# Gated cross-attention and routed FFN: the first norm ahead of the mask, the first k tile by VectorE, the last round as a program of its own, and the first expert tile's padding written at a fixed place

## The chip, the cores and the metric

One core of a Trainium2 chip. The metric is the device time of one launch in microseconds (us). The kernel before takes 773.65 us (median of 3 runs, 771.97 to 775.14).

## The reference

Inputs: x of 8 batches x 512 rows x 256 columns in float32, a context of the same shape, a mask that is the same for every query row, two scalar gates. Cut to what matters:

```python
q = layernorm(x) @ wq.T + bq;  k = ctx @ wk.T + bk;  v = ctx @ wv.T + bv      # 16 heads of 16
scores = where(mask == 0, -1e9, q . k / 4)
x = x + tanh(g_xattn) * (softmax(scores) @ v @ wo.T + bo)
z = layernorm(x)
comb = the two largest of softmax(z @ router_w + router_b)                    # 8 experts
for e in range(8):
    output += comb[:, e] * (gelu(z @ up[e].T) @ down[e].T)                    # 1024 hidden columns
x = x + tanh(g_ffn) * output
```

The mask leaves at most 64 keys visible, and the kernel finds this out at run time; then only those keys are used ("few" in the names below).

## The kernel before, in words

**Start.** SyncE (SP) issues loads in the order fixed constants, mask, x of batch 0, the gates, the four weights, six small constants. VectorE (DVE) makes the mask in bf16 (L1280), then the statistics and the Newton steps of the first layer norm (L1284, L1285), and only then goes on with what PE has counted of the mask: seen keys, their ranks, the picked indices, `ctx_i` (L1317). PE waits for that index before anything else. Then DVE scales wo and bo by the gate and takes the low parts of all four weights (L1326); each matrix is kept as a high and a low part in float32r, and a product takes three matmuls (helper at L760). Every engine then branches to the few-key program (`both`, L286).

**Prologue of the few-key program.** Four transposes of x per half, projection to q, transposes of the gathered context rows, projection to k. The keys go into `KD4`, a block-diagonal tile of 8 heads x 64 keys: it was zeroed by GpSimd (POOL), and `few_keys` on SP (L418 to L424) copies 8 head blocks of `kb` into it and 2 blocks of `ct` into `ctv`, 10 DMAs behind `k_in`, which PE waits for at its first score. Then 8 scores of 3 matmuls each, whose maxima DVE takes (L1565), the values, and the transposed maxima.

**Rounds.** `rounds` (L310) runs `few_body` for b = 0 to 7 (2 to 6 in a loop) and then `few_tail`. Round b has the softmax and the attention of batch b, the projections and scores of b + 1, the second norm and router of b - 1, and GpSimd's scatter of b - 2: 8 indirect DMAs (L1802) that put rows with their weights into `routed`, an array in HBM with one region for each expert. `FEW_ROUND` assigns the eight PSUM banks. In round 7 what belongs to batch 8 is skipped, but the order stays: the high part of OT of batch 7 is ScalarE's (ACT) `attended`, its second half behind `exp_logits(6)`, the low part is GpSimd's (L1851), and the output projection of batch 7, its norm, router and scatter come in `few_tail`, behind rank(6). The first expert's weights are loaded in round 7 and split by ACT (L703) and DVE (L1685) in the tail.

**Experts.** A final count gives the number of 256-row tiles of each expert. GpSimd writes two padding blocks per expert behind its last row, 16 indirect DMAs in the order of the experts (L1866). SP loads the first tile's rows (`xe`, L467) once batch 7 is scattered and the padding of expert 0 is written; all further `xe` and `meta` loads (L476, L479) wait for the padding of all the other experts (`pads_in`, in `expert`, L469). For a tile PE transposes xe, does up(0), up(1), up(2), down(0), up(3), down(1), transposes the xe of the next tile, and does down(2), down(3). DVE multiplies by the token's weight from `meta` (L1741), GpSimd adds two blocks of rows to the output (L1878), and the `meta` of the next tile is loaded only after that.

Of the kernel before, what the change touches and what calls it, by code (L numbers as in the profile page):

```python
# [6 lines left out]
F32 = mybir.dt.float32  # L7
# [37 lines left out]
def in_turn(items):  # L45
# [23 lines left out]
FEW_TAIL = [(("rank", B - 2), 2), (("proj", 0), 0), (("proj", 1), 1), (("x2t", 0), 4), (("x2t", 1), 7), (("logits",), 3), (("rank",), 5)]  # L69
# [11 lines left out]
         "ctx_rows": QT,  # L81
         "max_cols": 2 * P,
# [21 lines left out]
def xattn_moe(nc, t):  # L104
# [3 lines left out]
    with ExitStack() as ctx:  # L108
# [121 lines left out]
        for i in range(2):  # L230
# [18 lines left out]
        names = """gates_in fixed_in mask_in mask_t_in sel_in weights_in const_in wo_in  # L249
            sel_ready weights_hi wo_scaled const_done mask_made seen_counted seen_made ranked picked index_full index_ready  # L250
            flag_done mask_ready gates few_zero few_ready inv_wide wo_ready wo_hi
            x_in ctx_in xres_in guess1 guess2 step1 step2 scale1 scale2 scaled xn_done xres_done hi_done
            neg_done st_full exp_done av_done av_free ot_hi ot_ready x1_done x1_stored xn2_done k_in
            log_in log_exp comb_done slots_done scattered chain_v chain_m zeroed
            counted tiles_done pads_set pads_in w_dma w_hi w_lo w_first pads0_in w_pool x_dma meta_dma
# [54 lines left out]
        def rounds(eng, prologue, body, tail):  # L310
# [14 lines left out]
            body(B - 1, work(B - 1))  # L325
            tail(Work(FEW_TAIL, [start.used[i] + B * used[i] for i in range(8)], work(B - 1)))
# [28 lines left out]
        def _(sp):  # L355
            sp.dma_start(fixed[:, :], t["fixed"]).then_inc(s["fixed_in"], 16)
            sp.dma_start(raw_mask, t["mask"].rearrange("(t p) k -> p t k", p=P)).then_inc(s["mask_in"], 16)
            sp.dma_start(xin[:, :, :], t["x"][0].rearrange("(q p) d -> p q d", p=P)).then_inc(s["x_in"], 16)
            sp.dma_start(gate_x[:, :], t["g_xattn"].unsqueeze(0).to_broadcast([P, 1])).then_inc(s["gates_in"], 16)
            sp.dma_start(gate_f[:, :], t["g_ffn"].unsqueeze(0).to_broadcast([P, 1])).then_inc(s["gates_in"], 16)  # L360
            for n in WEIGHTS:
                sp.dma_start(raw_w[n], t[n].rearrange("(k p) n -> p k n", p=P)).then_inc(s["weights_in"], 16)
# [53 lines left out]

            def few_keys(b):

                col = bass.ds(b * KEYS, KEYS)
                for h in range(8):  # L420
                    r = slice(DH * h, DH * h + DH)
                    sp.dma_start(KD4[r, :, :, h, :].bitcast(F32), kb[r, :, :, col].bitcast(F32)).then_inc(s["k_in"], 16)
                for x_ in range(2):
                    sp.dma_start(ctv[:, :, :, x_ * KEYS:(x_ + 1) * KEYS].bitcast(F32), ct[:, :, :, col].bitcast(F32)).then_inc(s["k_in"], 16)  # L424

            def few_prologue(w):
                load_xres(0)
                load_x(1, 1)
                for m in range(2):
                    sp.wait_ge(free[w.bank(("k", m))], w.before(("k", m)) + 1)  # L430
                sp.wait_ge(s["few_zero"], 1)
                few_keys(0)
                load_x(2, 2)

            def few_body(b, w):
                if has(b, 1):
                    wait_reg(sp, full[w.bank(("st", 1, 3))], w.before(("st", 1, 3)) + 1)
                    few_keys(b + 1)
                    load_x(b + 3, x_row(b, 3))
                else:  # L440
                    sp.wait_ge(s["xn_done"], B + 1)
                    sp.wait_ge(s["x_in"], 16 * (B + 2))
                    load_w(0)
# [6 lines left out]
            def few_tail(w):  # L450
                for i in range(2):
                    sp.wait_ge(free[w.bank(("proj", i))], w.before(("proj", i)) + 1)
                store_x1(B - 1)
# [5 lines left out]
            both(sp, lambda: rounds(sp, few_prologue, few_body, few_tail), lambda: batches(sp, prologue, body, tail))  # L459
# [32 lines left out]
            with sp.Fori(0, E) as e:  # L492
# [4 lines left out]
        def _(act):  # L497
            def normalise(k, x_, dst):
                for q in range(QT):
# [7 lines left out]

            act.wait_ge(s["gates_in"], 32)
            nc.scalar.activation(gate_x[:, :], gate_x[:, :], ACT.Tanh).then_inc(s["gates"], 1)
            nc.scalar.activation(gate_f[:, :], gate_f[:, :], ACT.Tanh).then_inc(s["gates"], 1)  # L510
            normalise1(0)
            act.wait_ge(s["weights_in"], 64)
            for n in WEIGHTS:
                if n == "wo":
                    act.wait_ge(s["wo_scaled"], 1)
                nc.scalar.activation(Wr[n][:, 0, :, :], raw_w[n], ACT.Copy).then_inc(s["weights_hi"], 1)
# [147 lines left out]
            def few_normalise2(n, to):  # L664

                if to is pay:
                    act.wait_ge(s["scattered"], 16 * 8 * n + 16)
                act.wait_ge(s["scaled"], n + 3)
                normalise(1, x1, to).then_inc(s["xn2_done"], 1)
# [6 lines left out]
            def few_body(b, w):  # L676
                few_exps(b, w, 0)
                few_exps(b, w, 1)
                if has(b, 1):
                    split(w, [("xt", 0), ("xt", 1)])  # L680
                copy_num(w, 0)
                if has(b, 1):
                    split(w, [("q", 0), ("q", 1)])
                copy_num(w, 1)
                copy_den(w)
                if has(b, 1):
# [1271 lines left out]
```

## Time and profile before

| | us |
|---|---|
| median of the runs | 773.65 |
| the profiled execution | 779.58 |
| its span | 777.8 |
| PE busy | 656.8 (84%) |
| DVE busy | 404.4 (52%) |
| ACT busy | 349.5 (45%) |
| POOL busy | 241.6 (31%) |
| mean granted TensorE clock | 0.917 |

The engine shares are averages over three stages: the start and prologue (0 to 60 us), the rounds (60 to about 311 us) and the experts (from about 322 us). Of a wait the trace names what came last. A granted clock of 1.00 is 2.4 GHz, 0.50 is 1.2 GHz.

### The profile page before, as it was taken

To read this page: it belongs to the slowest core of one execution; us is meant where nothing else is said; L and a number is where in the kernel's file an instruction comes from. 1 tells how busy PE (TensorE), PEld (TensorE's weight loads), DVE (VectorE), ACT (ScalarE), POOL (GpSimd) and SP (SyncE) were. 2 spreads that over 40 slices of the span, in tenths; PEclk is the share of its full clock that TensorE was granted. 3 is DMA by queue.
4 is the path that set the end of the run, shared out by engine and by line. 5 is a ranking of instruction groups with operands and counts; after the bars stand their busy time and mean duration, and the time that the engine had idled before them with its cause. 6 is when DMAs were issued, how large, how long until landed. Compare 5 with 4: busy or idle time off the path is not lost.

```text
span 777.8 us, 15462 instructions
## 1 busy us (share of the span) xinstructions
PE 656.8 (84%) x5118; PEld 592.6 (76%) x5119; DVE 404.4 (52%) x996; ACT 349.5 (45%) x624; POOL 241.6 (31%) x191
## 2 busy tenths in 40 slices
PE   1648899989989653059999999999999999999993
PEld 0534676666667352059999999999999999999993
DVE  5454688888888536143543545335335335333331
ACT  2216465565555431042643645445445435443441
POOL 2300124535535522751321331321322322322322
PEclk9969999899999755578999999999999999999997
DMA  5210124234236405325353353523525323323322
GB/s 182 81 48 20 49 84 154 59 107 152 69 97 225 142 14 178 114 85 150 43 154 52 42 156 52 147 47 53 147 44 148 55 44 51 45 42 48 50 42 27
DMA packets 75211, 68.09 MB, mean 88 GB/s; under 512 B 28272, under 2 KB 69744, under 8 KB 75184
## 3 DMA queue, kind: packets, MB, share of 16 engines
q1 hardware_dynamic: 52816, 34.11, 15.9%
q0 software_dynamic: 14496, 21.09, 14.7%
q10 hardware_dynamic: 7872, 12.58, 4.8%
q8 instruction: 10, 0.16, 0.1%
q14 instruction: 17, 0.14, 0.1%
HBM read 39.87 MB, written 24.75 MB: 83 GB/s over the span
## 4 chain that ended last, share of the span: by engine, by line
PE 68%; DVE 14%; issue 7%; POOL 4%; ACT 3%; DMA 2%; DVEq 1%; POOLq 0%; SPq 0%; ACTq 0%
PE ps L760 63%; PE ps L822 2%; PE ps L1207 2%; DVE st L1238 2%; POOL routed L1866 2%; POOL routed L1802 2%; DMA xin<-in_x 1%; DVE lg L1436 1%; DVE MX L1565 1%; ACT xn L500 1%; DVE lg L1423 1%; DVE x L1597 1%; ACT prob L635 1%; DVE mv L1241 1%; DVE nw L1255 0%
## 5 line engine op out<-in xcount | busy, mean ns | idle before, releaser
L760 PE MATMUL ps<-dn_r,hr_r 128*128 128x256 f32 x1728 | 224.6, 282 | 0.0
L760 PE MATMUL ps<-xet_r,up_r 128*128 128x256 f32 x1728 | 214.3, 281 | 3.0 <-DVE xet_r L1719 1.6
L760 PEld LDWEIGHTS ps<-dn_r,hr_r 128*128 128x128 f32 x1728 | 211.6, 190 | 0.0
L760 PEld LDWEIGHTS ps<-xet_r,up_r 128*128 128x128 f32 x1728 | 206.9, 190 | 4.8 <-issue 4.8
L1878 POOL DMA_INDIRECT out_rows<-ye,meta x72 | 113.2, 1573 | 313.3 <-DVE ye L1741 285.0
L1731 DVE TENSOR_TENSOR hr_r<-hf,hr_r 128x512 fp32r<-128x512 f32 x144 | 99.6, 692 | 157.2 <-ACT hf L733 157.2
L732 ACT ACTIVATE hr_r<-ps 128x512 fp32r<-128x512 f32 x144 | 86.5, 601 | 193.4 <-PE ps L760 193.4
L733 ACT ACTIVATE hf<-ps 128x512 f32<-128x512 f32 x144 | 86.1, 598 | 0.0
L1802 POOL DMA_INDIRECT routed<-pay,slot_i x56 | 54.6, 976 | 57.1 <-DVEq L1472 42.2
L760 PE MATMUL ps<-KD_r,qb_r 128*128 128x512 f32 x192 | 54.4, 423 | 10.1 <-issue 10.1
L1741 DVE TENSOR_SCALAR ye<-ps,meta 128x256 f32<-128x256 f32 x72 | 31.5, 480 | 59.3 <-PE ps L760 55.1
L760 PEld LDWEIGHTS ps<-KD_r,qb_r 128*128 128x128 f32 x192 | 36.0, 199 | 23.8 <-issue 16.4
L715 ACT ACTIVATE xet_r<-ps 128x512 fp32r<-128x512 f32 x37 | 22.5, 608 | 55.1 <-PE ps L1207 30.4
L1719 DVE TENSOR_TENSOR xet_r<-ps,xet_r 128x512 fp32r<-128x512 f32 x37 | 25.5, 690 | 40.9 <-ACT xet_r L715 40.9
L1565 DVE TENSOR_REDUCE MX<-ps 128x8 f32<-128x512 f32 x64 | 41.1, 678 | 9.1 <-PE ps L760 8.9
L1851 POOL TENSOR_TENSOR OT_r<-att,OT_r 128x512 fp32r<-128x512 f32 x16 | 20.2, 1276 | 65.2 <-ACT OT_r L662 65.2
L1794 POOL TENSOR_TENSOR xres<-xres,gbo_b 128x1024 f32<-128x1024 f32 x8 | 18.8, 2352 | 56.8 <-DMA xres<-in_x 56.6
L635 ACT ACTIVATE prob<-ps 128x512 f32<-128x512 f32 x64 | 32.2, 628 | 7.2 <-PE ps L760 7.2
L760 PEld LDWEIGHTS ps<-wo_r,OT_r 128*128 128x128 f32 x192 | 28.2, 223 | 9.2 <-DVE x L1597 3.5
L760 PE MATMUL ps<-wo_r,OT_r 128*128 128x256 f32 x192 | 31.2, 321 | 4.1 <-DVE x L1597 3.2
L760 PEld LDWEIGHTS ps<-xt_r,wq_r 128*128 128x128 f32 x96 | 19.0, 205 | 14.2 <-issue 6.1
L1207 PE MATMUL ps<-fixed,xe 128*128 128x128 f32 x144 | 22.1, 277 | 8.3 <-DMA xe<-routed 8.3
(171 smaller groups left out, 684.5 us busy)
## 6 DMA issues: line engine op xcount, KB each, us to landing
xe<-routed SPq DMA_DIRECT2D x37, 265.0 KB
up_raw<-in_up ACTq DMA_DIRECT2D x6, 1024.0 KB, 5.7
dn_raw<-in_down ACTq DMA_DIRECT2D x6, 1024.0 KB, 8.3
xin<-in_x SPq DMA_DIRECT2D x10, 512.0 KB, 3.6
xres<-in_x SPq DMA_DIRECT2D x8, 512.0 KB, 5.1
out_rows<-x SPq DMA_DIRECT2D x8, 512.0 KB, 6.1
ctv_r<-ct_r SPq DMA_DIRECT2D x16, 128.0 KB
up_raw<-in_up SPq DMA_DIRECT2D x2, 1024.0 KB, 6.2
```

What stands on the lines that cost most here:

```text
L635: nc.scalar.activation(prob[:, m, p, :], ps[:, w.bank(item), :], ACT.Exp, scale=SCALE).then_inc(free[w.bank(item)], 1)
L715: nc.scalar.activation(xet[:, 0, :, :], ps[:, 5, :].rearrange("p (k n) -> p k n", k=2), ACT.Copy).then_inc(s["xt_hi"], 1)
L732: nc.scalar.activation(hr[:, 0, p, :], bank, ACT.Gelu)
L733: nc.scalar.activation(hf[:, p, :], bank, ACT.Gelu).then_inc(s["act_f"], 1)
L760: return pe.matmul(o, a, b_, start=start, stop=stop, skip_group_check=True)
L1207: ins = pe.transpose(ps[:, 5, k * TILE + h * P:k * TILE + (h + 1) * P], xe[:, h, k * P:(k + 1) * P], ident[:, :])
L1565: v.tensor_reduce(MX[:, q, :].rearrange("p (g r) -> p g r", r=32)[:, :, 2 * m:2 * m + 2], bank.rearrange("p (g x n) -> p g x n", g=4, x=2) ...
L1719: v.tensor_tensor(xet[:, 1, :, :], ps[:, 5, :].rearrange("p (k n) -> p k n", k=2), xet[:, 0, :, :].bitcast(F32), ALU.subtract).then_inc(s[ ...
L1731: v.tensor_tensor(hr[:, 1, p, :], hf[:, p, :], hr[:, 0, p, :].bitcast(F32), ALU.subtract).then_inc(s["h_lo"], 1)
L1741: ins = v.tensor_scalar(ye[:, half, :], ps[:, 3 + half, 0:D], meta[:, half, bass.ds(e + 1, 1)], None, ALU.mult)
L1802: pool.indirect_dma_start(routed, bass.IndirectOffsetOnAxis(ap=slot_i[:, slots, j, q:q + 1], axis=0), src[:, q, :], None).then_inc(s["scat ...
L1878: pool.indirect_dma_start(out, bass.IndirectOffsetOnAxis(ap=meta[:, half, 0:1].bitcast(I32), axis=0), ye[:, half, :], None, compute_op=ALU ...
```

## The change

1. **Start.** SP loads x first, then mask, fixed constants, the four weights (wq and wk counted apart from wv and wo), the gates, the rest. DVE does the norm first, then the mask. ACT scales wo and bo. GpSimd takes the low parts of wv and wo, behind its context gathers; DVE those of wq and wk.
2. **First k tile.** GpSimd no longer zeroes `KD4`; VectorE writes it for batch 0, by multiplying the keys with a 0/1 column for each head. Only `ctv` still comes by 2 DMAs. The later rounds copy as before. In the prologue DVE's queue gets another order too.
3. **Last round and drain.** Round 7 and the tail become `few_last`: both output projections earlier, the low part of OT by DVE, the residual of batch 7 loaded into `xn`, the scatters of batches 5, 6 and 7 in it, and the weight splits spread between routers.
4. **Padding.** `pay_last` holds 256 padding rows (zeros and a spare token number) which GpSimd writes to the first tile's place at the start. The first `xe` load doesn't wait for padding. GpSimd then pads expert 1, waits for that load, and pads 0 and 2 to 7. Expert 0 waits for the padding of 0 and 1 alone, the others for the rest.

```diff
@@ sync
+            sp.dma_start(xin[:, :, :], t["x"][0]...).then_inc(s["x_in"], 16)
+            sp.dma_start(raw_mask, ...).then_inc(s["mask_in"], 16)
             sp.dma_start(fixed[:, :], t["fixed"]).then_inc(s["fixed_in"], 16)
...
-                sp.wait_ge(s["few_zero"], 1)
-                few_keys(0)
+                few_context(0)
                 load_x(2, 2)
...
+            def few_last(w, w_end):
+                sp.wait_ge(s["xn_done"], B + 1)
+                sp.dma_start(xn[:, :, :], t["x"][B - 1]...).then_inc(s["xlast_in"], 16)
+                sp.wait_ge(s["x_in"], 16 * (B + 2))
+                load_w(0)
+                for n, part in enumerate((w, w_end)):
+                    for i in range(2):
+                        sp.wait_ge(free[part.bank(("proj", i))], part.before(("proj", i)) + 1)
+                    store_x1(B - 2 + n)
...
-            sp.wait_ge(s["pads0_in"], 16 * 2)
+            sp.wait_ge(s["first_rows"], 16)
             sp.dma_start(xe[:, :, :], routed[0:TILE, :]...).then_inc(s["x_dma"], 16)
...
-                sp.wait_ge(s["pads_in"], 16 * 2 * (E - 1))
+                if isinstance(e, int):
+                    for name in ("pads0_in", "pads1_in"):
+                        sp.wait_ge(s[name], 16 * 2)
+                else:
+                    sp.wait_ge(s["pads_in"], 16 * 2 * (E - 2))
@@ scalar
+            def few_last(w, w_end):
+                few_exps(B - 1, w, 0)
+                few_exps(B - 1, w, 1)
+                copy_num(w, 0)
+                copy_num(w, 1)
+                copy_den(w)
+                widen(w, 0)
+                widen(w, 1)
+                act.wait_ge(s["scaled"], B + 1)
+                normalise(1, x1, pay_last, range(2))
+                attended(w, 0)
+                attended(w, 1)
+                normalise(1, x1, pay_last, range(2, QT)).then_inc(s["xn2_done"], 1)
+                copy_x2t(w)
+                act.wait_ge(s["w_dma"], 32)
+                for j in range(4):
+                    nc.scalar.activation(w_part(0, 0, j), w_raw(j), ACT.Copy).then_inc(s["w_first"], 1)
+                act.wait_ge(s["scattered"], 16 * 8 * (B - 2) + 16)
+                act.wait_ge(s["scaled"], B + 2)
+                normalise(1, x1, pay, range(1))
+                exp_logits(B - 2)
+                normalise(1, x1, pay, range(1, QT)).then_inc(s["xn2_done"], 1)
+                copy_x2t(w_end)
+                exp_logits(B - 1)
@@ tensor
+            def few_last(w, w_end):
+                few_shifted(w, 0)
+                few_shifted(w, 1)
+                projs(w, B - 2)
+                few_av(w, 0)
+                few_av(w, 1)
+                rank(w, B - 3, ("rank", B - 3))
+                turn_den(w)
+                spread(w, B - 1, 0)
+                spread(w, B - 1, 1)
+                projs(w_end, B - 1)
+                turn_x2(w, B - 2, pay_last)
                 logits(w)
-                rank(w, B - 1)
+                rank(w, B - 2)
+                turn_x2(w_end, B - 1)
+                logits(w_end)
+                rank(w_end, B - 1)
@@ vector, prologue
+                    c(low_keys(slice(0, KEYS)))
+                    for c_ in range(2):
+                        if c_:
+                            c.wait()
+                        v.tensor_tensor(KD4[:, c_, m, :, :], kb[:, c_, m, 0:KEYS]...to_broadcast([P, 8, KEYS]),
+                                        view["heads"].unsqueeze(2).to_broadcast([P, 8, KEYS]), ALU.mult).then_inc(s["k_made"], 1)
+                    low_keys(slice(KEYS, S)).then_inc(free[w.bank(item)], 1)
@@ vector, last round
+                few_residual(w, B - 2, 0)
+                few_residual(w, B - 2, 1)
+                few_stats2(c, w)
+                place(c, w, ("rank", B - 3))
+                invert(w)
+                newton(c, slice(1, 2), s["scaled"])
+                for m in range(2):
+                    attend(w, m)
+                for m in range(2):
+                    dve.wait_ge(s["ot_hi"], 2 * B - 2 + m + 1)
+                    v.tensor_tensor(OT[:, 1, m, :], att[:, m, :], OT[:, 0, m, :].bitcast(F32), ALU.subtract).then_inc(s["ot_ready"], 1)
+                dve.wait_ge(s["xn2_done"], B - 1)
+                for i in range(2):
+                    few_residual(w_end, B - 1, i, xn)
+                few_stats2(c, w_end)
+                newton(c, slice(1, 2), s["scaled"])
+                choose(c, w, B - 2, pay_last)
                 place(c, w, ("rank",), 1)
+                low_first(range(2))
+                choose(c, w_end, B - 1)
+                place(c, w_end)
+                low_first(range(2, 4))
@@ gpsimd
-            g_.tensor_copy(KD4[:, :, :, :, :]..., zeros).then_inc(s["zeroed"], 1)
+            g_.memset(pay_last[:, 0:2, :], 0.0).then_inc(s["zeroed"], 1)
...
+            pool.wait_ge(s["first_made"], 1)
+            pool.dma_start(routed[0:TILE, :]..., pay_last[:, 0:2, :]).then_inc(s["first_rows"], 16)
...
+            def few_last(w, w_end):
+                pool.wait_ge(s["xlast_in"], 16)
+                with_bias(xn)
+                scatter(B - 3)
+                scatter(B - 2, pay_last, 1)
+                scatter(B - 1)
...
-            for e in range(E):
+            for e in (1, 0, *range(2, E)):
+                if e == 0:
+                    pool.wait_ge(s["x_dma"], 16)
                 for h in range(2):
                     pool.indirect_dma_start(routed, ...pad_i[:, h, e:e + 1]..., pads[:, h, :], None)
```

## Rows read from the trace of the kernel before

**Rows 1.** The page's part 2: PE's busy tenths in 40 slices of 19.4 us

```profile
PE   1648899989989653059999999999999999999993
```

**Rows 2.** The chain that ended last, start and prologue: start us, us, what

```profile
1.70 9.14 DMA xin<-in_x
...
15.34 0.17 DVE seen L1291
...
26.57 5.29 PE ps L760 x12
...
39.27 10.13 issue
...
60.24 1.20 PE ps L760 x9
```

**Rows 3.** SP in the prologue, by time: start us, us, engine line op

```profile
40.85 5.37 SPq L422 DMA_DIRECT2D KD_r<-kb_r  x8
46.26 1.40 SPq L424 DMA_DIRECT2D ctv_r<-ct_r  x2
```

**Rows 4.** DVE in the start and prologue, by time

```profile
20.13 0.16 DVE L1317 TENSOR_TENSOR ctx_i<-ps,fixed 128x4 int32<-128x4 f32 x1 [1.17 <-PE ps L760]
...
55.90 2.77 DVE L1565 TENSOR_REDUCE MX<-ps 128x8 f32<-128x512 f32 x4 [0.31 <-PE ps L760]
```

**Rows 5.** DMA issues of 0 to 60 us: KB each, us to landing

```profile
xres<-in_x SPq DMA_DIRECT2D x1, 512.0 KB, 3.4
```

**Rows 6.** Stretches in the prologue: busy PE, PEld, DVE, ACT, POOL; PEclk, DMA, GB/s

```profile
54.00:55.00 1.00, 1.00 (x4) 0.80 (x3) 0.41 (x2) 0.00 (x0) 0.00 (x0) 0.50 0.00 0
55.00:56.00 1.00, 1.00 (x5) 0.77 (x4) 0.69 (x2) 0.00 (x0) 0.00 (x0) 0.80 0.00 0
```

**Rows 7.** The chain from the last output projection to the slots of batch 7

```profile
285.18 5.64 PE ps L760 x29
...
304.68 0.20 DVE lg L1418
...
310.69 0.18 DVE slot_i L1470
```

**Rows 8.** DVE in round 7, by time: the last attention product

```profile
268.60 0.69 DVE L1588 TENSOR_TENSOR att<-num_s,ps 128x512 f32<-128x512 f32 x1 [0.82 <-PE ps L822]
```

**Rows 9.** POOL from round 7 to the padding, by time

```profile
281.51 1.27 POOL L1851 TENSOR_TENSOR OT_r<-att,OT_r 128x512 fp32r<-128x512 f32 x1 [3.45 <-ACT OT_r L662]
...
311.74 0.96 POOL L1802 DMA_INDIRECT routed<-pay_last,slot_i  x1 [13.54 <-DVEq L1472]
...
320.59 0.96 POOL L1802 DMA_INDIRECT routed<-pay_last,slot_i  x1 [0.30 <-issue]
...
323.12 0.96 POOL L1866 DMA_INDIRECT routed<-pads,pad_i  x1 [0.30 <-issue]
...
337.03 1.94 POOL L1866 DMA_INDIRECT routed<-pads,pad_i  x1 [0.30 <-issue]
```

**Rows 10.** PE at the first expert tile, by time

```profile
329.25 1.09 PE L1162 MATMUL ps<-fixed,xe 128*128 128x128 f32 x4 [16.07 <-DMA xe<-routed]
...
350.37 1.11 PE L1207 MATMUL ps<-fixed,xe 128*128 128x128 f32 x4 [8.34 <-DMA xe<-routed]
```

**Rows 11.** The chain that ended last, first two expert tiles

```profile
351.48 13.12 PE ps L760 x96
...
365.03 11.12 PE ps L760 x96
```

**Rows 12.** DVE at the first expert tile, by time

```profile
336.92 1.23 DVE L1734 TENSOR_TENSOR up_r<-up_raw,up_r 128x1024 fp32r<-128x1024 f32 x1 [0.25 <-ACT up_r L738]
...
356.65 0.88 DVE L1741 TENSOR_SCALAR ye<-ps,meta 128x256 f32<-128x256 f32 x2 [3.81 <-PE ps L760]
```

**Rows 13.** SP in the second expert tile, by time

```profile
364.80 0.37 SPq L479 DMA_DIRECT2D meta<-routed  x1
```

**Rows 14.** DMA issues of 300 to 352 us: KB each, us to landing

```profile
meta<-routed SPq DMA_DIRECT2D x1, 9.0 KB, 2.4
```

More of the change, by code:

```diff
@@ L81 @@
          "ctx_rows": QT,
+         "heads": 8,
          "max_cols": 2 * P,
@@ L308, in batches, with rounds @@
             tail(Work(TAIL, [start.used[i] + B * used[i] for i in range(8)]))
-        def rounds(eng, prologue, body, tail):
+        def rounds(eng, prologue, body, last):
             start = Work(FEW_START, [0] * 8)
@@ L324, in rounds, with part @@
                 body(b, work(b))
-            body(B - 1, work(B - 1))
-            tail(Work(FEW_TAIL, [start.used[i] + B * used[i] for i in range(8)], work(B - 1)))
+            def part(tag):
+                return Work([(item if mine == tag else (mine, item), bank) for mine, item, bank in FEW_LAST],
+                            [start.used[i] + (B - 1) * used[i] for i in range(8)], work(B - 2))
+            last(part(0), part(1))
         def has(b, far):
@@ L448, in few_body @@
                     store_x1(b - 1)
[L450 to L453, printed above, removed]
+            def few_last(w, w_end):
+                sp.wait_ge(s["xn_done"], B + 1)
+                sp.dma_start(xn[:, :, :], t["x"][B - 1].rearrange("(q p) d -> p q d", p=P)).then_inc(s["xlast_in"], 16)
+                sp.wait_ge(s["x_in"], 16 * (B + 2))
[4 more added lines that the diff above has]
+                    store_x1(B - 2 + n)
             def load_w(e):
@@ L490, in nxt_row @@
                 return ((e + 1) % E) * CAP
-            with sp.Fori(0, E) as e:
+            expert(0)
+            with sp.Fori(1, E) as e:
                 expert(e)
@@ L497, in _, with normalise @@
         def _(act):
-            def normalise(k, x_, dst):
-                for q in range(QT):
+            def normalise(k, x_, dst, rows=range(QT)):
+                for q in rows:
                     ins = nc.scalar.activation(dst[:, q, 0:D], x_[:, q, :], ACT.Identity, scale=nw[:, 1, k, q:q + 1], bias=nw[:, 4, k, q:q + 1])
@@ L1153, in _ @@
+            both(pe, lambda: rounds(pe, few_prologue, few_body, few_last), lambda: batches(pe, prologue, body, tail))
             pe.wait_ge(s["slots_done"], B)
@@ L1553, in _ @@
             STATS, NEWTON, CHOOSE, PLACE = 8, 12, 20, 6
-            few_chained = {"start": STATS + NEWTON, "first": STATS + NEWTON, "second": 2 * STATS + NEWTON + CHOOSE,
-                           "round": 2 * STATS + NEWTON + CHOOSE + PLACE, "last": STATS + NEWTON + CHOOSE + PLACE,
-                           "tail": STATS + NEWTON + CHOOSE + 2 * PLACE}
+            few_chained = {"start": STATS + NEWTON + 2, "first": STATS + NEWTON, "second": 2 * STATS + NEWTON + CHOOSE,
+                           "round": 2 * STATS + NEWTON + CHOOSE + PLACE}
             def few_low(w, b, item):
@@ L1633, in few_body @@
                 if isinstance(b, int):
-                    kind = "first" if b == 0 else "second" if b == 1 else "last"
+                    kind = "first" if b == 0 else "second"
                 c = Chain(dve, s["chain_v"], base)
-                next_, last = has(b, 1), has(b, -1)
+                last = has(b, -1)
                 if last:
@@ L1673, in few_body, with low_first @@
                 assert c.n == few_chained[kind], (c.n, kind)
-            def few_tail(w):
-                c = Chain(dve, s["chain_v"], ch.n + few_chained["start"] + few_chained["first"] + few_chained["second"]
-                          + (B - 3) * few_chained["round"] + few_chained["last"])
-                place(c, w, ("rank", B - 2))
-                for i in range(2):
-                    few_residual(w, B - 1, i)
-                few_stats2(c, w)
-                newton(c, slice(1, 2), s["scaled"])
-                for j in range(4):
+            def low_first(parts):
+                for j in parts:
@@ L1684, in few_tail @@
                     dve.wait_ge(s["w_first"], j + 1)
                     v.tensor_tensor(w_part(0, 1, j), w_raw(j), w_part(0, 0, j).bitcast(F32), ALU.subtract).then_inc(s["w_lo"], 1)
-                choose(c, w, B - 1, pay_last)
-                place(c, w, ("rank",), 1)
-                assert c.n == few_chained["tail"], c.n
-            both(dve, lambda: rounds(dve, few_prologue, few_body, few_tail), lambda: batches(dve, prologue, body, tail))
+            def few_last(w, w_end):
+                c = Chain(dve, s["chain_v"], ch.n + few_chained["start"] + few_chained["first"] + few_chained["second"] + (B - 3) * few_chained["round"])
+                few_residual(w, B - 2, 0)
[6 more added lines that the diff above has]
+                    attend(w, m)
+                for m in range(2):
+                    dve.wait_ge(s["ot_hi"], 2 * B - 2 + m + 1)
[6 more added lines that the diff above has]
+                choose(c, w, B - 2, pay_last)
+                place(c, w, ("rank",), 1)
+                low_first(range(2))
+                choose(c, w_end, B - 1)
+                place(c, w_end)
+                low_first(range(2, 4))
@@ L1693, in _ @@
+            both(dve, lambda: rounds(dve, few_prologue, few_body, few_last), lambda: batches(dve, prologue, body, tail))
             c = Chain(dve, s["chain_m"])
```

259 lines of the change are left out of this document (132 added, 127 removed).

## The prediction

> **What bounds the kernel now.** I read the busy tenths in 40 slices first [rows 1]. PE is full from the nineteenth slice on, so the experts are PE's own work, and the change leaves it alone. PE has gaps in two places: the first three slices, and slices 14 to 18. So I read the chain of waits and each engine's order of time for these two.
>
> At the start, x lands at 10.84 us, and the norm lies between it and `seen` at 15.34 [rows 2]. The index comes at 20.13 [rows 4], and the projection to q starts at 26.57. After the k projection the chain has 10.13 us of "issue" [rows 2]. SP shows what it is: 8 copies of keys, then 2 of context, from 40.85 to 47.66 [rows 3], and their landing. Round 0 starts at 60.24 [rows 2].
>
> At the end of the rounds, the attention product of batch 7 ends at 269.3 [rows 8], but the low part of OT runs at 281.5 [rows 9] and the projection at 285.2 [rows 7]. Slots stand at 310.87 [rows 7]. GpSimd then issues 8 scatters, 311.74 to 321.55, one per 1.27, and 16 padding blocks behind them [rows 9]. PE starts the first tile at 329.25, would be at its middle at 342.03, and sits idle for 8.34 until the next `xe` at 350.37 [rows 10], as that waits for all padding.
>
> **Start, -4.** With x first, its 512 KB should land about 3.4 after issue (another load of that size [rows 5]), at 4.2 instead of 10.84. The norm (10.84 to 15.34, 4.5) ends at 8.7. The mask's landing was hidden; behind x and mask the chain now starts at about 10 with the mask's conversion. The fixed constants move from first to third place in the queue; their bytes complete the same three loads that ended at 10.84, so DVE's uses of them come at 11. `seen` can then start at 11.5, 3.8 sooner, and with it the index, at 16.3: the low part of wq (0.7) fits in DVE's idle 1.17 before it [rows 4]. Behind the index PE no longer waits for wv, wo and bo. ACT is late next: its queue now has tanh, both scalings and wo ahead of the first high part of x, and the scalings wait for the gates and constants, moved behind the weights. DVE used both right behind the index at 20.13 without a wait, which is all that the trace tells of their landing; so ACT may be held to 20, with no later bound from a row. GpSimd's 265 KB of early padding shares the engines. Between no gain from it and all of PE's wait, the q projection starts 3 to 5.5 earlier; I take 4.2 (22.4), as the 3.8 is measured.
>
> **First k tile, -9.5 and -1.** Per half: a low part of 64 columns (0.2), two products of 128x512 and the rest of the low part (0.65). For the product the nearest row is the product of that size, 0.69 [rows 8]; its operand is PSUM and the new one's a broadcast, so the bounds are 0.6 and twice that. Ahead in DVE's queue stand 12 Newton steps and three small setups, 3.4, beside the k projection (4.6). Shifted by 4.2, PE's projection ends at 35.1; the first half stands at 35.7. So 10.13 shrinks to 0.6: -9.5. The 2 context copies still pass SP, but the values need them some 7 later. The old zeroing leaves GpSimd; it hid nothing. GpSimd's weights (2 x 1.3 behind its gathers) end near 24.5; the values need them at 41.
>
> Late next is DVE: its maxima begin after the second half, at 38.4, and take 0.69 each (2.77 for four [rows 4]): 43.9, and round 0 at 45.4. That stands if PE gives a score in 0.69. A 512-column matmul took 0.44 in the q projection [rows 2], and in warm tiles 11.12/96 x 2 = 0.23 [rows 11]: a score of three is 1.3 or 0.7. Before, the first scores ran at the lower level after the idle, and the clock rose near 55 [rows 6]. Now the k projection runs into the scores, so I take the upper level; the lower costs 2.6. Start and prologue: 60.24 - 45.4 = 14.8. Rounds 0 to 6 are unchanged.
>
> **Last round, -9.** Two output projections side by side cost PE nothing more. Scatter(5) waits for a rank behind both attention products, and begins some 4 later than before; its landing is wanted only at 283. Newton stands ahead of the products, and ACT's two norm rows ahead of the high parts; together they delay OT by 0.4 and 1.0. Then low parts by DVE, 0.69 each: the projection starts at 270.8 instead of 285.2, takes 5.6, residual, statistics and Newton (5.3) end at 281.6. In the meantime PE transposes batch 6 and does its logits (2 + 0.7 + 3.6), to 282.9. choose(6) ends at 288; rank, transposes and logits of batch 7: 6.5, to 294.6. choose and place took 304.68 to 310.87 [rows 7], 6.2: slots at 300.8, against 310.87. But scatter(6) now starts only at 290.5, later than before, and DVE's splits of weights run beside it. Its eight end at 301.5 to 302, so the queue of GpSimd, not the slots, is late next. The last scatter ends at 312.5, not 321.55: -9.0. The second expert weight load now starts at 303 and runs beside the scatters; before it was over. That is 0 to 2 on landings, taken as nothing.
>
> **Padding, -11.6 and -2.** Before, `xe` was on PE 5.2 after the end of the issue it waited for (323.12 + 0.96 to 329.25 [rows 9, 10]). The padding of expert 0 falls out of that wait: `xe` on PE at 312.5 + 5.2 = 317.7, the tile's middle 12.8 later (342.03 - 329.25) at 330.5. The padding of expert 0 goes out at 318 to 320.6, lands 3 later, next `xe` at 325.5: before the middle, by 5. So the idle 8.34 goes. 350.37 - 330.5 = 19.9, of which 9.0 is told above; 10.9. The second half of the tile and the next ran cold after the idle: 13.12 against 11.12 [rows 11], and transposes 0.7: 2.7 more.
>
> **Against it, +2.** 12 padding blocks now stand in GpSimd's queue ahead of the first output rows. A block took 1.27 with the gap, but beside DVE's splits of weights (1.23 each [rows 12]) 1.94 + 0.30 [rows 9]. With 5 of 12 slowed, the queue is free at 339 to 341; the first rows of `ye` come at 333. From `ye` (356.65 [rows 12]) to the next `meta` on chip (364.80 + 2.4 [rows 13, 14]) it is 10.55, against a tile of 11.57. Late rows thus make DVE late once, at the second tile, and PE at down(0) behind it, with about 3 of slack: PE loses 0 to 4, I take 2, and each later tile wins back 1.
>
> The Trainium skill (SBUF — State Buffer, Who interferes with whom) holds that a VectorE product with both inputs in SBUF takes only the shared read side from GpSimd, and infers that writing descriptors isn't slowed. By it the 12 blocks stay at 1.27 and the queue is free at 334.7. The slowed block [rows 9] beside the splits [rows 12] speaks against it here.
>
> **Sum.** 14.8 + 9.0 + 10.9 + 2.7 - 2 = 35.4. The profiled execution took 779.58, span 777.8, so it would be 744.2; the median of runs lies 5.9 below it, and the gaps aren't a matter of that difference: 773.65 - 35.4 = **738.2**.
>
> **Rivals.**
> - **No backlog** (0.20): the padding blocks cost PE nothing. Gain 37.4, 736.2. For: 3 us of slack. Against: [rows 9].
> - **ACT and the clock hold the prologue, scatter(7) lands late** (0.20): ACT waits for the late constants (+1.5), scores at 1.2 GHz (+2.6), landings +2, stall 4: gain 27.3, 746.3.
> - **The early first tile brings nothing** (0.04): the next `xe` still comes behind all padding, because the wait for the first load holds GpSimd up. Then the middle of the first tile moves only by 9.0, less 4 of added wait: gain 20, 753.7. Against: only 4 blocks are needed, which is 5 us.
> - **The loop of `meta` becomes the bound, slower** (0.02): place, the experts. From `ye` over GpSimd's two writes and the `meta` load back to `ye` it is 10.55, 1.0 below PE's tile. It decides once the loop is longer than 11.57; there are 36 tiles (72 output writes), so to lose the 35.4 and 0.5% more it must take 12.65, 2.1 longer on each: 778. Nothing in the change touches it past the second tile.
>
> 0.5% (3.9 us) is about what a measurement of this kernel can tell from no change. The forecast itself has 0.53; a hundredth is left for a gain eaten by something unseen. Faster 0.97, same 0.01, slower 0.02. The range takes in the first two rivals and what the bounds give on both sides (start 5.5, no cost on landings): gain 26.5 to 41, 732.5 to 747.
>
> **What would show it.** Right: the norm ends before the mask's conversion; no "issue" gap of 10 us, round 0 near 45; granted clock 1.00 through the scores; the last scatter ends 14.8 + 9.0 sooner, near 298; PE's idle at the middle of the first tile gone; a stall of some 2 us at down(0) of the second or third tile. Wrong: ACT's first high part of x behind constants after 21; MX waiting for scores at 1.3 each; the padding of expert 0 after 325; PE waiting for DVE in every tile.

## The result, and the profile after

The changed kernel takes 738.62 us (median of 5 runs, 735.35 to 739.34), the kernel before 773.65 beside it. The ratio is 0.9541, 95% interval 0.9511 to 0.957: 35.0 us less, where 738.2 and a gain of 35.4 were forecast. In two later sets the unchanged new kernel had medians of 736.99 and 736.94, beside 774.97 and 773.76 for the one before.

The profiled execution of after took 735.35 (span 733.5), one of its shortest; that of before, 779.58, was longer than any run of its set. The two profiles therefore differ by 44.3 and must not be read as the gain. A second profile of each (spans 772.9 and 737.8, difference 35.1) lies near the medians. This table is worked out from starts and ends in the four traces:

| stretch, us | before, 1st | before, 2nd | after, 1st | after, 2nd | change, 2nd pair | forecast |
|---|---|---|---|---|---|---|
| start to round 0 | 60.24 | 56.69 | 41.31 | 42.16 | -14.5 | -14.8 |
| round 0 to round 7 | 190.36 | 189.82 | 191.32 | 192.21 | +2.4 | 0 |
| round 7 to the last scatter's end | 70.95 | 70.39 | 57.90 | 58.57 | -11.8 | -9.0 |
| last scatter to the middle of the first tile | 28.82 | 28.55 | 19.94 | 19.88 | -8.7 | -10.9 |
| from there to the end | 427.43 | 427.45 | 423.03 | 424.98 | -2.5 | -2.7 + 2 |

The page's part 2 of after, busy tenths in 40 slices of 18.3 us, against [rows 1]:

```profile
PE   2778998997989640699999999999999999999993
```

The gap at the end of the rounds is four slices (6406), where it was five longer ones (65305).

DVE at the start of after, in order of time:

```profile
8.51 0.16 DVE L1309 SCALAR_TENSOR_TENSOR nw<-mv,nw 128x4 f32<-128x4 f32 x1
8.80 1.23 DVE L1330 TENSOR_SCALAR mask_s<-raw 128x2048 bf16<-128x2048 int32 x1
...
15.50 0.16 DVE L1372 TENSOR_TENSOR ctx_i<-ps,fixed 128x4 int32<-128x4 f32 x1 [0.58 <-PE ps L795]
```

The norm ends at 8.67, the mask follows at once, and the index comes at 15.50 instead of 20.13 [rows 4]. ACT's queue, which I took to be late next:

```profile
15.57 0.51 ACT L535 ACTIVATE gbo_b<-gbo_b,gate_x 128x256 f32<-128x256 f32 x1 [0.28 <-DMA rb<-in_router_b]
15.99 0.61 ACT L537 ACTIVATE wo_r<-pay 128x512 fp32r<-128x512 f32 x1
17.85 0.60 ACT L543 ACTIVATE xt_r<-ps 128x512 fp32r<-128x512 f32 x1 [1.24 <-PE ps L857]
```

It waits 0.28 us for the last constant, is through at 16.6, and then waits for PE's transposes. PE in the prologue:

```profile
20.17 4.79 PE L795 MATMUL ps<-xt_r,wq_r 128*128 128x512 f32 x12 [1.50 <-DVE xt_r L1392]
...
27.81 3.00 PE L795 MATMUL ps<-ct_r,wk_r 128*128 128x512 f32 x12 [1.98 <-DVE ct_r L1392]
32.49 5.82 PE L795 MATMUL ps<-KD_r,qb_r 128*128 128x512 f32 x24 [1.67 <-issue]
...
40.00 0.63 PE L857 MATMUL ps<-fixed,MX 128*128 128x128 f32 x4 [0.99 <-DVE MX L1611]
41.31 0.96 PE L795 MATMUL ps<-qb_r,KD_r 32*128 32x512 f32 x12 [0.69 <-ACT MS_r L661]
```

Of the 10.13 [rows 2] between the k projection and the scores 1.67 are left. Before the transposed maxima PE now waits for DVE:

```profile
31.10 1.28 DVE L1681 TENSOR_TENSOR KD_r<-kb_r,fixed 128x512 fp32r<-128x512 f32 x2
...
34.88 4.87 DVE L1611 TENSOR_REDUCE MX<-ps 128x8 f32<-128x512 f32 x8
```

A product with a broadcast operand costs 0.6, the lower end of my range, and eight maxima in a row 0.61 each. The scores ran at a granted clock of 1.00 here.

In the last round the projection of batch 7 starts 19.1 us after the round's start (34.7 before, 285.3 - 250.6). GpSimd's queue:

```profile
278.41 0.97 POOL L1879 DMA_INDIRECT routed<-pay_last,slot_i  x1 [0.30 <-issue]
280.27 1.34 POOL L1879 DMA_INDIRECT routed<-pay,slot_i  x1 [0.89 <-DVEq L1519]
...
289.56 0.97 POOL L1879 DMA_INDIRECT routed<-pay,slot_i  x1 [0.30 <-issue]
```

Scatter(6) ends at 279.38, and the slots of batch 7 stand at 279.39, so queue and slots are late together. Then SP and PE at the first tile:

```profile
281.93 0.38 SPq L466 DMA_DIRECT2D up_raw<-in_up  x1
...
294.96 0.37 SPq L477 DMA_DIRECT2D xe<-routed  x1
```

```profile
297.82 1.08 PE L1210 MATMUL ps<-fixed,xe 128*128 128x128 f32 x4 [16.33 <-DMA xe<-routed]
...
310.47 0.60 PE L1255 MATMUL ps<-fixed,xe 128*128 128x128 f32 x4
```

The second line has no idle in brackets: the 8.34 of [rows 10] are gone. But xe is on PE 7.29 after the end of the last scatter's issue (290.53), not 5.2. SP issues that load only at 294.96, 4.43 after the last scatter, when all scattered rows have landed; from there it is 2.86. So it is the scattered rows that are late. The second expert's weights, issued at 281.93, are on the way beside them.

### The profile page after: what moved, and what is told of

It is laid out like the page before. It is cut to its first block, busy times and chain, and to the rows that moved or that the text cites. A ratio compares the mean times of both kernels' runs of the same rounds, so it can differ in the third digit from the quotient of the medians.

```text
span 733.5 us, 15429 instructions
## 1 busy us (share of the span) xinstructions
PE 639.5 (87%) x5118; PEld 579.2 (79%) x5119; DVE 407.1 (55%) x1001; ACT 350.9 (48%) x626; POOL 240.4 (33%) x192
## 4 chain that ended last, share of the span: by engine, by line
PE 70%; DVE 17%; issue 5%; ACT 3%; DMA 2%; POOL 1%; DVEq 1%; POOLq 0%; SPq 0%; ACTq 0%
PE ps L795 65%; PE ps L857 3%; DVE st L1286 2%; PE ps L1255 2%; DVE MX L1611 1%; DVE lg L1470 1%; DVE lg L1483 1%; DMA raw<-in_mask 1%; ACT xn L515 1%; POOL routed L1879 1%; DVE x L1643 1%; DVE lg L1485 1%; DMA routed<-pay,slot_i 1%; DVE nw L1307 1%; DVE nw L1305 1%
## 5 line engine op out<-in xcount | busy, mean ns | idle before, releaser
L795 PEld LDWEIGHTS ps<-dn_r,hr_r 128*128 128x128 f32 x1728 | 209.5, 188 | 0.0
L795 PE MATMUL ps<-KD_r,qb_r 128*128 128x512 f32 x192 | 51.6, 406 | 1.7 <-issue 1.7
L795 PEld LDWEIGHTS ps<-KD_r,qb_r 128*128 128x128 f32 x192 | 33.9, 188 | 14.8 <-issue 7.9
L795 PEld LDWEIGHTS ps<-wo_r,OT_r 128*128 128x128 f32 x192 | 26.4, 210 | 15.5 <-DVE x L1643 6.2
L795 PE MATMUL ps<-wo_r,OT_r 128*128 128x256 f32 x192 | 29.2, 308 | 10.3 <-DVE x L1643 5.0
L1871 POOL TENSOR_TENSOR xres<-xres,gbo_b 128x1024 f32<-128x1024 f32 x7 | 16.5, 2351 | 59.3 <-DMA xres<-in_x 59.0
L1937 POOL TENSOR_TENSOR OT_r<-att,OT_r 128x512 fp32r<-128x512 f32 x14 | 17.7, 1278 | 36.7 <-ACT OT_r L683 36.7
L795 PE MATMUL ps<-xt_r,wq_r 128*128 128x512 f32 x96 | 25.9, 422 | 1.5 <-DVE xt_r L1392 1.5
```

What stands on the lines that cost most here:

```text
L795: return pe.matmul(o, a, b_, start=start, stop=stop, skip_group_check=True)
```

## The experiments

The first four each undo one part in the changed kernel; their set had no run of the changed kernel itself, so I compare medians with 737 to 738.6 and rely on the stretches. The kernel before had 774.8 beside them. Over 738.6 the four medians add up to 30.6, over 737 to 37.1, against the 35.0 of the whole change, so the four parts account for it with little left over.

**The norm behind the mask again.**

```diff
+            sp.dma_start(fixed[:, :], t["fixed"]).then_inc(s["fixed_in"], 16)
+            sp.dma_start(raw_mask, ...).then_inc(s["mask_in"], 16)
             sp.dma_start(xin[:, :, :], t["x"][0]...).then_inc(s["x_in"], 16)
...
+            dve.wait_ge(s["mask_in"], 16)
+            v.tensor_scalar(mask_s[:, :, :], raw_mask, ...).then_inc(s["mask_made"], 1)
             dve.wait_ge(s["x_in"], 16)
             stats(ch, 0)
             newton(ch, slice(0, 1), s["scale1"])
```

> The changed kernel with the first norm behind the mask again: SyncE loads constants, mask, x in the old order, and VectorE makes the mask first, then the norm. All else stays changed. Theory (the 4.5 us norm stood between the mask and the index, and 5 us came back with it): round 0 starts 4 to 5 us later than the 41.3 of the changed kernel, time +4 to +5, near 743. Rival (the index was not what the prologue waited for, the removed waits for weights and constants were): round 0 moves by under 1.5 us, time within 1.5 of 738.6.

742.76. Round 0 starts at 46.18, 4.0 to 4.9 later than in the two profiles of after, and the q projection at 25.30 instead of 20.17, 5.1 later. The theory holds: the norm was on the chain with its 4.5. The edit also puts the loads back in their old order, so that DVE waits for x until 11.37; norm and load order are undone together here and weren't told apart.

**Batch 0's key tile by DMA again.**

```diff
-                few_context(0)
+                few_keys(0)
...
-                        pe.wait_ge(s["k_made"], 2 * m + 2)
+                        pe.wait_ge(s["k_in"], 16 * 10)
```

> The changed kernel with batch 0's key tile again zeroed by GpSimd and filled by 8 DMAs on SyncE. All else stays changed. Theory (the copies' issue and landing were 9.5 us of the chain, and the idle in them brought TensorE's clock down, another 2 to 3): an issue gap of 9 to 10 us ahead of the first score, granted clock 0.50 in the scores, round 0 later by 12 to 13 us, time near 751. Rival (only the copies, the clock has no part): round 0 later by 9 to 10, granted clock 1.00 in the scores, time near 748.

747.18. PE in its prologue:

```profile
41.40 7.46 PE L796 MATMUL ps<-KD_r,qb_r 128*128 128x512 f32 x24 [10.22 <-issue]
```

The gap is back in full. Round 0 starts at 51.16, 9.0 to 9.8 later, not 12 to 13, and the time is near the rival's 748. The scores ran at a granted clock of 0.50 up to 44 and 1.00 from 46, which looks like the theory's second half. But the second profile of the changed kernel, without the gap, has this:

```profile
32.49 7.37 PE L795 MATMUL ps<-KD_r,qb_r 128*128 128x512 f32 x24 [1.86 <-issue]
```

Here too the granted clock fell to 0.50, from 34 to 37 us, behind a wait of no more than 1.86. In the eleven profiles without the copies (the later ones included) the scores took 5.8 in seven and 7.4 in four, against 7.46 with them. So the copies are the cause of what came back, and no share of the clock in it is shown.

**The last round of before.** `FEW_LAST` and `few_last` out, `FEW_TAIL`, `few_tail` and the skips in.

```diff
-            last(part(0), part(1))
+            body(B - 1, work(B - 1))
+            tail(Work(FEW_TAIL, [start.used[i] + B * used[i] for i in range(8)], work(B - 1)))
```

> The changed kernel with round 7 and the tail of before, order of work and engines alike, and start, key tile and padding as changed. Theory (the new last round is worth what the two profiles show, 13 us from the start of round 7 to the last scatter, and costs 2 to 3 in the landing of rows because the second expert's weights are loaded beside the scatters): the stretch from round 7's start to the end of the last scatter is 70 to 71 us instead of 57.9, and the first xe is on TensorE 5 us behind the last scatter's end instead of 7.3; time +10 to +11, near 749. Rival (my prediction: 9 us): time +9 with the stretch at 67, near 747. Second rival (most of the 13 is the clock of that one profiled execution): time +5 or less, under 744.

747.94. Round 7 to the last scatter is 71.09, 12.5 to 13.2 longer than in the two profiles of after (and 14.7 longer than in a third one told of below); my 9.0 was too small. The last scatter and PE's first xe:

```profile
302.06 0.97 POOL L1848 DMA_INDIRECT routed<-pay_last,slot_i  x1 [0.30 <-issue]
```

```profile
308.10 1.09 PE L1181 MATMUL ps<-fixed,xe 128*128 128x128 f32 x4 [13.77 <-DMA xe<-routed]
```

From 303.03 to 308.10 it is 5.07. So the new last round gains about 12.5 and gives 1.6 to 2.2 back in the landing.

**The padding of before** (the early write stays in, nothing needs it).

```diff
-            for e in (1, 0, *range(2, E)):
-                if e == 0:
-                    pool.wait_ge(s["x_dma"], 16)
+            for e in range(E):
```

> The changed kernel with the padding of before: experts in the order 0 to 7, no wait for the first xe load in GpSimd's queue, the first xe load behind the padding of expert 0, and expert 0 behind all padding. The early write of 256 padding rows stays, it has no reader that needs it. Theory: TensorE idles 8 to 9 us in the middle of the first tile, the clock falls, the next tile takes 13.1 instead of 11.1; the first tile starts 2.5 later: time +13 to +14, near 752. Rival (the padding in GpSimd's queue then costs the experts something that the stall hid): time +10 or less.

747.17. PE in the first tile:

```profile
300.52 1.09 PE L1210 MATMUL ps<-fixed,xe 128*128 128x128 f32 x4 [16.45 <-DMA xe<-routed]
...
321.51 1.11 PE L1255 MATMUL ps<-fixed,xe 128*128 128x128 f32 x4 [8.10 <-DMA xe<-routed]
```

The idle of 8.1 is back, the next tile is at 335.68, 14.17 after the middle instead of 11.56, and the rest takes 427.39, as in both profiles of before. By the stretches the part is worth 8.8 and 2.4 against the second profile of after, and 7.3 and 2.7 against the third (in which the first tile came later): 10 to 11.2; by medians 8.6 to 10.2. That is under the 13 to 14 of my theory, and the medians reach the rival's "+10 or less". What the theory had too much is the 2.5 of the first tile's start. The first tile started 7.69 behind the last scatter, against 6.1 to 7.7 in the seven profiles that keep the load beside the scatters and don't have this wait (6.9 on average): most of the wait for expert 0's padding was hidden behind rows that land late anyway.

**The changed kernel again, and the one before.**

> The changed kernel once more, unchanged, beside the others of this set. Theory (its first profiled execution was a short one: the clock was up in the last round's projection and logits by chance): a second profile shows round 7 to the last scatter at 57.5 to 62 us and a median within 1.5 us of 738.6. Rival (57.9 is what the new order always takes): 57.9 again within 0.5.

> The kernel before once more, one look. Theory (its profiled execution of 779.6 was a long one): a span under 776, and the stretch from round 0 to round 7 or the experts shorter by the difference; the start, the 10.1 us gap, round 7 to the last scatter (71) and the idle in the first tile (8.3) the same within 1 us.

736.99 and, in a single run, 774.66. The stretches stand in the table. For the kernel before, the start was the part that was long in the first profile, not the rounds or the experts: my expectation failed in its place. PE in the second profile of before:

```profile
33.98 2.98 PE L760 MATMUL ps<-ct_r,wk_r 128*128 128x512 f32 x12 [1.98 <-DVE ct_r L1345]
47.10 7.30 PE L760 MATMUL ps<-KD_r,qb_r 128*128 128x512 f32 x24 [10.14 <-issue]
```

The k projection took 4.57 in the first, with the granted clock at 0.63 over it, and 2.98 here at 1.00; the scores 8.54 and 7.30. That is 2.8 of the 3.55 by which its round 0 was sooner. In after the stretch from round 7 was 58.57, within my expected band and not the rival's 57.90.

**All four low parts ahead of choose(7)**, so that `w_lo` lets SP load the second expert's weights earlier.

```diff
-                low_first(range(2))
+                low_first(range(4))
                 choose(c, w_end, B - 1)
                 place(c, w_end)
-                low_first(range(2, 4))
```

> The changed kernel with all four low parts of the first expert's weights taken ahead of choose(7), where VectorE idled 2.2 us for the logits, instead of two behind place(7). So the second expert's weights are loaded some 8 us earlier, and are on chip before the last scatter. Theory (the load beside the last scatter makes its rows land late: 7.3 us from the last scatter to xe on TensorE against 5.1 with the old last round): 7.3 falls to 5.1 to 5.5, the last scatter ends 0.4 to 1 earlier or at the same time, time -2 to -3, near 736. Rival (the 7.3 is the scatters' own, from the shorter distance between them): no change within 0.5.

> The kernel with all four low parts ahead of choose(7) once more. In its first profile xe came 4.8 instead of 6.6 to 7.3 behind the last scatter, but its median was only 0.5 below its neighbour's. Theory (2 us are gained there and the medians hide it in a spread of 3): over both sets its median is 1 to 2.5 below the changed kernel's, and xe again at 4.8 to 5.1. Rival (the gain is given back later, in the first tile or the loads): xe at 4.8, and the time within 0.5.

SP's load and PE's first xe in the first of the two:

```profile
275.32 0.38 SPq L466 DMA_DIRECT2D up_raw<-in_up  x1
```

```profile
297.68 1.09 PE L1210 MATMUL ps<-fixed,xe 128*128 128x128 f32 x4 [11.50 <-DMA xe<-routed]
```

The last scatter ended at 292.88: 4.80; in the repeat 4.98, against 7.29, 6.63 and 7.72 in three profiles of after, and 6.09 to 6.97 in four experiments that leave this part alone. SP's issue of the xe load tells when the rows have landed:

```profile
294.40 0.37 SPq L477 DMA_DIRECT2D xe<-routed  x1
```

That is 1.52 behind the last scatter (1.54 in the repeat), where it is 3.4 to 4.9 with the load beside the scatters. So the rows do land late beside the load, and xe is on PE later by about 2. Medians are 736.45 (changed kernel 736.99) and 734.64 (736.94). Over the 11 runs of each the medians are 735.64 and 736.99, means 735.52 and 737.03; resampling these runs gives a difference of the means of -0.4 to -2.7. So it is 1.5 us faster than the changed kernel, in the two sets together; the first set alone doesn't show it.

**The second expert's load behind the first xe load.**

```diff
-            sp.wait_ge(s["w_lo"], 4)
-            load_w(1)
...
             sp.dma_start(xe[:, :, :], routed[0:TILE, :]...).then_inc(s["x_dma"], 16)
+            sp.wait_ge(s["w_lo"], 4)
+            load_w(1)
```

> The changed kernel with the load of the second expert's weights behind the first xe load in SyncE's queue, all else as changed. Theory (contention of that load with the scattered rows and xe): xe on TensorE 5.1 to 5.5 behind the last scatter instead of 7.3; the load now runs beside the first tile, with ScalarE wanting it 6.5 us after xe arrives, which it makes by about 1 us or misses by as much: time -1 to -3. Rival (landings are not held by the load): 7.3 stays and ScalarE's split waits for the load, time 0 to +2.

736.64; xe at 5.63 behind the last scatter. SP issues the xe load 1.55 behind it, so the rows land in time again, with DVE's order and the scatters left as they are: the load itself was the cause. The xe load, now beside the weights, takes 4.08 to PE instead of 2.69 to 2.86. The median can't tell the time from the neighbour's 736.99; the mean of the five runs is 735.28, so this version may be as good as the one before it.

**The changed kernel a third time, and the low parts of wv and wo on VectorE.**

```diff
-            ch(low_weights("wk"))
+            for name in ("wk", "wv", "wo"):
+                ch(low_weights(name))
```

> The changed kernel a third time, as the neighbour of the three beside it: median within 1.5 us of 737.8, round 7 to the last scatter 57.5 to 58.6.

> The changed kernel with the low parts of wv and wo on VectorE again, ahead of what TensorE waits for before the q projection, and GpSimd free of them. Theory (the prologue gained 5 us by the norm's place and 1.4 to 1.8 by not waiting for weights that the projection to q doesn't need): q projection starts 1.2 to 1.8 later than 20.2, time +1.2 to +1.8. Rival (ScalarE's first high part of x is what it waits for, so VectorE has that time free): no change within 0.5.

736.94, with 56.41 for the last round, a little outside my band, and 735.73. PE with the four low parts on DVE:

```profile
20.15 5.01 PE L795 MATMUL ps<-xt_r,wq_r 128*128 128x512 f32 x12 [1.50 <-DVE xt_r L1393]
```

20.15 against 20.17: the rival holds for the place that the edit touches. The median is 1.2 below the neighbour's, more than the rival's 0.5 and against the direction of the theory; nothing in the start explains it. DVE is through at 17.4 and has to wait for ACT's high part anyway. So moving two subtractions to GpSimd is worth nothing. What shortened the way from index to q projection from 6.4 to 4.7 stands in the trace of before, in DVE's order of time:

```profile
22.69 0.68 DVE L1326 TENSOR_TENSOR wo_r<-pay,wo_r 128x512 fp32r<-128x512 f32 x1
24.51 0.30 DVE L1612 CAST max_w_r<-fixed 128x256 fp32r<-128x256 f32 x1 [1.14 <-issue]
...
25.14 1.28 DVE L1345 TENSOR_TENSOR xt_r<-ps,xt_r 128x512 fp32r<-128x512 f32 x2
```

ACT's first high part of x was there at 23.08, so PE waited for DVE's queue. Ahead of the low part of x stood three things that the changed kernel has elsewhere: the scalings of wo and bo (0.66, now ACT's), the low part of wq (0.6, now ahead of the index) and the small setups (0.63, now beside the k projection). With 1.9 less in the queue DVE would be there at 23.25, just behind ACT; that fits the 1.7 gained. It is read from the trace; these three weren't tried apart.

**GpSimd's queue 5.7 us later.**

```diff
+            for n in range(12):
+                g_.memset(idle[:, n, :], 0.0)
             pool.wait_ge(s["tiles_done"], 1)
```

> The changed kernel with 12 memsets of 128x512 on GpSimd (about 0.5 us each, nothing reads them) behind the last padding block and ahead of the first output rows, so that its queue is free 5.5 to 6 us later. It prices the backlog. Theory (the first tile's output rows already came so late that VectorE was 2.2 us late at the second tile, and TensorE had under 0.5 us of slack left at down(0)): TensorE waits 5 to 6 us for VectorE once, at the down(0) of the third tile, and all later tiles have none; time +5 to +6, to which the clock may add 1 to 2. Rival (there are 3 us of slack, as predicted, or the next tiles win it back): +3 or less. Second rival (once late, always late): more than one stall, time above +8.

743.48, 6.5 above its neighbour. PE at the third tile:

```profile
334.04 2.92 PE L796 MATMUL ps<-dn_r,hr_r 128*128 128x256 f32 x12 [4.14 <-DVE hr_r L1805]
336.76 2.47 PE L796 MATMUL ps<-xet_r,up_r 128*128 128x256 f32 x12
```

One wait of 4.14, then 24 matmuls slower by 1.4 and 0.9 than the usual 1.53 and 1.54, at a granted clock of 0.50 from 334 to 338 us; no such wait after that. From the tile's middle to the end it is 431.48, 6.6 more than the 424.9 of after. In the changed kernel the same place looks so, DVE and PE:

```profile
327.52 0.88 DVE L1814 TENSOR_SCALAR ye<-ps,meta 128x256 f32<-128x256 f32 x2 [3.53 <-DMA meta<-routed]
```

```profile
325.29 4.25 PE L795 MATMUL ps<-xet_r,up_r 128*128 128x256 f32 x36
329.38 1.53 PE L795 MATMUL ps<-dn_r,hr_r 128*128 128x256 f32 x12
```

DVE waits for `meta` until 2.2 us behind the tile's end, but the high and low parts for down(0) are made at 329.0, and down(0) starts at 329.38 without idle. The backlog uses up the slack, all but 0.4, and costs nothing; 5.7 more of it cost 6.5, and I estimate from this that each further microsecond would cost about one.

## Why the prediction was right, and where it wasn't

**The sum** was right to 0.4 us because terms missed both ways. By the second pair of profiles the gains forecast less those measured are, row by row of the table, +0.3, +2.4, -2.8, +2.2 and -1.8.

**Start.** 4.2 was forecast for the q projection and it came 6.4 sooner, at 20.17, not 22.4 and outside my bounds of 3 to 5.5. The index came 4.6 sooner instead of 3.8, and the way from there to the q projection took 4.7, where I took 6.1. The step that failed is "ACT is late next": the last constants were on chip at 15.5. I had bounded them only by their first use and held that the trace tells no more. It does, in the DMA issues of before:

```profile
gbo_b<-in_bo SPq DMA_DIRECT2D x1, 128.0 KB, 4.9
```

Issued at 11.60, it was on chip at 16.5, and not at 20.

**First k tile.** The 10.13 became 1.67, where I had 0.6; this held. The 1.1 is a queue of DVE's: the 3.4 of Newton steps and setups were to hide behind a k projection of 4.6, and it took 3.0. That the scores run at the upper level because the k projection runs into them was true in the first profile (1.00) and not in the second (0.50 for 3 us). It cost 0.9 at round 0 and not the 2.6 that I had named, as PE waits there for DVE's maxima, which end at 39.75 in the first profile and at 40.59 in the second. So the clock in the first was luck, and little hung on it. That round 0 began at 41.3 to 42.2 instead of 45.4 comes from the 2.2 above and 1.6 in the k projection, at the higher clock. But before, too, round 0 began at 56.7 in the second profile. My baseline of 60.24 held a k projection that ran partly at the lower clock, by chance. That 14.5 came out near 14.8 is luck: I had both starts too late by nearly the same, 3.5 and 3.2.

**Rounds 0 to 6.** I put them at nothing. They took 189.2 to 192.5 in fourteen profiles, of all the kernels told of here. Round 0 alone varies by 1.7: 24.63 in the first profile of before, with a granted clock of 0.83 in its first 9.8 us, and 23.00 in the second, at 1.00. The 2.4 of the second pair lies in the spread; the averages are 190.1 for the two profiles of before and 190.9 for the other twelve, and whether this 0.8 is real wasn't settled.

**Last round.** The order of events was as told, the size too small: 58 from the start of the round where I had 61.9. The mis-sized step is the way to choose(6), which began 29.4 after the round's start, not 32.3. I had put the logits of batch 6 at 3.6 behind a cold projection; they took 1.92 at a granted clock of 1.00 and were no longer what it waited for. Residual, statistics and Newton of batch 7, forecast to end at 31.0, ended at 29.5, as the projection began at 19.1 and not 20.2. Scatter(6), "late next", came to be no later than the slots. In the second pair the last scatter ends 24.0 sooner, beside 23.8 forecast: the 2.8 gained here beyond the forecast make up for the 2.4 lost in rounds 0 to 6.

**Padding.** The idle and the cold second half went as forecast (2.7 of cold tile against 2.4 to 2.7). The mis-sized step is "taken as nothing": the second weight load beside the scatters costs about 2 of the 10.9, as two experiments show. And letting the first load go ahead of expert 0's padding (two blocks, 2.5 us) brought about 0.8 in the first tile's start, 7.69 behind the last scatter with that wait and 6.1 to 7.7 without, since the rows came late anyway.

**The backlog.** 2 us were forecast, none came. Blocks beside DVE's splits were slow as told:

```profile
304.37 0.97 POOL L1957 DMA_INDIRECT routed<-pads,pad_i  x1 [0.30 <-issue]
305.65 1.91 POOL L1957 DMA_INDIRECT routed<-pads,pad_i  x1 [0.30 <-issue]
307.86 1.62 POOL L1957 DMA_INDIRECT routed<-pads,pad_i  x1 [0.30 <-issue]
```

Only four of twelve were, not five, and the queue was free at 318.8, 21.0 after xe, where I had 21.3 to 23.3. So the rival "no backlog" was right in its effect. The inference of the Trainium skill (SBUF — State Buffer, Who interferes with whom), that such products leave descriptor writing alone, doesn't agree with these rows: 0.97 becomes 1.6 to 1.9 from the block at 305.65 on, where DVE's splits of 1.23 begin at 305.48, and is back when they end. One product of 128x512 at 304.53 left the block at 304.37 alone.

The rival with the slow prologue fell: the constants weren't late, and of its terms the 2 on the landings came, and 0.9 of the scores' 2.6 in some profiles. "The early first tile brings nothing" fell with the idle of 8.34. The loop of `meta` never became the bound, not even with the queue 5.7 later.

## What to carry to other kernels

Measure a cover by what ends behind it: a wait that is taken away is worth its length less the next thing that is late, here rows in flight behind expert 0's padding. A large load released by a semaphore late in a stage can land among small scattered writes; releasing it one step earlier, into an idle of the engine that gates it, bought 2 us of landing. When stretches of two profiles are subtracted, take a second profile of each side first: one start moved by 3.5 us without any change, 2.8 of it in two groups of matmuls whose clock differed.

## What the runs showed of the hardware that wasn't expected

- Scattered rows with 2 MB of weights in flight had landed 3.4 to 4.9 us after the last issue and reached PE, by way of the xe load, after 6.1 to 7.7 us; with the load finished before, 1.5 to 1.6 and 4.8 to 5.1. With the load right behind the xe load it was 1.55 and 5.63.
- After a wait of 4.14 us in the middle of full-rate tiles, the next 24 matmuls took 5.4 instead of 3.1 us together, at a granted clock of 0.50.
- Same instructions, same order: 12 matmuls of 512 columns took 2.97 to 3.00 us in ten of the changed kernel's profiles and its variants', and 4.57 to 4.59 in two; the 24 of the scores 5.8 or 7.4. What decides between them wasn't found.
